# Another order for the opening stage of a Mamba, attention and expert kernel

### What is the reference?

```python
xz = x @ in_proj_w.T
xi, z = jnp.split(xz, 2, axis=-1)
xi = silu(causal_conv(xi, conv_w) + conv_b)             # 4 taps
dt, Bm, Cm = split(xi @ x_proj_w.T)                     # 8, 16 and 16 columns
dt = softplus(dt @ dt_w.T + dt_b)
dA = exp(dt[..., None] * -exp(A_log))                   # 16 states for each of 256 channels
dBu = (dt * xi)[..., None] * Bm
h = dA * h + dBu                                        # a scan along 32 tokens
y = (sum(h * C) + xi * D) * silu(z)
out = y @ out_w.T
```

### What does the change do?

- The group norm's statistics are taken from the PSUM banks of the transposed x, and ScalarE, not VectorE, copies these to SBUF. ScalarE also moves the bias vector and the first two blocks of `w_conv`, and loads its tables by hand.
- The transposes of all weights but one stand ahead of the first convolution on TensorE; the group norm's two small products have a bank of their own area.
- Unit 0's x half 1 and dt half 0 go through `u_ps`, its z through `y_ps`; unit 1's x half 1 and one of the two products for `w_out` go through `y_ps` too.
- Unit 0's SiLU reads PSUM, by halves, and its softplus is made by halves: half 0 is finished by VectorE, half 1 by GpSimd (`prep_half`). Step 0 waits for half 0 alone.
- Unit 0's z, its SiLU, unit 1's x and `w_out` are emptied by ScalarE within steps 0 and 1.

```diff
 def fill_numbers():
-    order = [("x", 0, 0), ("x", 0, 1), ("z", 0, 0), ("z", 0, 1), ("dbl", 0, 0), ("dt", 0, 0), ("dt", 0, 1),
-             ("x", 1, 0), ("x", 1, 1)]
+    order = [("x", 0, 0), ("dbl", 0, 0), ("dt", 0, 1), ("x", 1, 0), ("w_out", 1, 0)]
...
@@ GpSimd
-            prep(0)
+            def prep_half():
+                pool.wait_ge(ln_done, 1)
+                pool.wait_ge(xi_done, 1)
+                pool.tensor_tensor(dt[:, 0, 1, :], dt[:, 0, 1, :], u[:, 0, 1, :], ALU.add).then_inc(dt_sum, 1)
+                pool.wait_ge(dt_sum, 1)
+                pool.wait_ge(dt00_ready, 1)
+                pool.tensor_tensor(u[:, 0, 1, :], dt[:, 0, 1, :], xi[:, 0, 1, :], ALU.mult).then_inc(u_done, 1)
+                pool.wait_ge(u_done, 1)
+                pool.memset(dt[:, 0, 1, :].rearrange("p (n t) -> p n t", t=L)[:, :, 0:1], FAR).then_inc(dt_ready, 1)
+            prep_half()
...
@@ ScalarE
+            act.preload_act_table_set("sqrt_and_others")
+            for i in range(4):
+                act.wait_ge(x_counted, i + 1)
+                act.activation(xT[:, CH * i:CH * i + CH], set_bank(i)[:, :], ACT.Copy).then_inc(x_out, 1)
+            act.wait_ge(set_filled, 5)
+            act.activation(vec[:, :], set_bank(4)[:, 0:ROWS], ACT.Copy).then_inc(set_act, 1)
...
-            for d in range(ND):
-                empty_x(0, d)
-            for d in range(ND):
-                empty_z(0, d)
-            silu(0)
+            act.wait_ge(fill, FILL["x", 0, 0])
+            act.activation(xi[:, 0, 0, :], work[:, :], ACT.Silu, bias=vec_bias(ROW_CB[0], 0)).then_inc(emptied, 1)
+            act.wait_ge(x01_filled, 1)
+            act.activation(xi[:, 0, 1, :], u_ps[:, :], ACT.Silu, bias=vec_bias(ROW_CB[0], 1)).then_inc(xi_done, 1)
+            act.preload_act_table_set("natural_log_exp_and_others")
             empty_rows(0)
-            for d in range(ND):
-                empty_dt(0, d)
-            softplus(0)
-            for d in range(ND):
-                empty_x(1, d)
-            copy_u(0, 0)
+            act.wait_ge(dt00_filled, 1)
+            act.activation(dt[:, 0, 0, :], u_ps[:, :], ACT.Relu, bias=vec_bias(ROW_DTB[0], 0)).then_inc(relu00_done, 1)
+            act.activation(u[:, 0, 0, :], u_ps[:, :], ACT.Abs, bias=vec_bias(ROW_DTB[0], 0)).then_inc(dt00_out, 1)
+            act.wait_ge(dt00_out, 1)
+            act.activation(u[:, 0, 0, :], u[:, 0, 0, :], ACT.Exp, scale=-1.0).then_inc(e00_done, 1)
+            act.wait_ge(e00_done, 1)
+            act.activation(u[:, 0, 0, :], u[:, 0, 0, :], ACT.Ln, bias=1.0).then_inc(ln00_done, 1)
+            act.wait_ge(fill, FILL["dt", 0, 1])
+            act.activation(dt[:, 0, 1, :], work[:, :], ACT.Relu, bias=vec_bias(ROW_DTB[0], 1)).then_inc(abs_done, 2)
+            act.activation(u[:, 0, 1, :], work[:, :], ACT.Abs, bias=vec_bias(ROW_DTB[0], 1)).then_inc(emptied, 1)
+            act.wait_ge(u00_done, 1)
+            act.activation(u_ps[:, :], u[:, 0, 0, :], ACT.Copy).then_inc(u_copied, 1)
+            act.wait_ge(emptied, FILL["dt", 0, 1])
+            act.activation(u[:, 0, 1, :], u[:, 0, 1, :], ACT.Exp, scale=-1.0).then_inc(e_done, 1)
+            act.wait_ge(e_done, 1)
+            act.wait_ge(abs_done, 2)
+            act.activation(u[:, 0, 1, :], u[:, 0, 1, :], ACT.Ln, bias=1.0).then_inc(ln_done, 1)
             act.wait_ge(decay_ready, 2)
-            act.wait_ge(set_dve, 12)
+            act.wait_ge(set_dve, 7)
             for n in range(UNITS):
                 for j in range(8):
                     exps(8 * n + j)
                     more = n + 1 < UNITS
+                    if (n, j) == (0, 0):
+                        act.wait_ge(z_filled, 2)
+                        act.activation(zs[:, 0, 1, :], y_ps[1][:, :], ACT.Copy).then_inc(z01_out, 1)
+                        empty_x(1, 0)
+                    if (n, j) == (0, 1):
+                        act.wait_ge(x11_filled, 1)
+                        act.activation(xi[:, 1, 1, :], y_ps[1][:, :], ACT.Identity, bias=vec_bias(ROW_CB[0], 1)).then_inc(x11_out, 1)
+                        act.wait_ge(w_out_filled, 1)
+                        act.activation(w_out[:, 0, :, :, :].rearrange("p r d c -> p (r d c)"), y_ps[0][:, :],
+                                       ACT.Copy).then_inc(w_out_made, 1)
...
@@ VectorE
             for i in range(4):
-                dve.tensor_copy(xT[:, CH * i:CH * i + CH], bank_of(i)[:, :]).then_inc(x_out, 1)
-            for i in range(4):
-                dve.wait_ge(x_out, i + 1)
-                dve.bn_stats(gn[:, 6 * i:6 * i + 6], xT[:, CH * i:CH * i + CH]).then_inc(dve_step, 1)
+                dve.bn_stats(gn[:, 6 * i:6 * i + 6], bank_of(i)[:, :]).then_inc(x_counted, 1)
...
+            dve.wait_ge(ln00_done, 1)
+            dve.wait_ge(relu00_done, 1)
+            dve.tensor_tensor(dt[:, 0, 0, :], dt[:, 0, 0, :], u[:, 0, 0, :], ALU.add).then_inc(sum00_done, 1)
...
+            dve.tensor_tensor(u[:, 0, 0, :], dt[:, 0, 0, :], xi[:, 0, 0, :], ALU.mult).then_inc(u00_done, 1)
+            dve.wait_ge(u00_done, 1)
+            dve.memset(dt[:, 0, 0, :].rearrange("p (n t) -> p n t", t=L)[:, :, 0:1], FAR).then_inc(dt00_ready, 1)
+            dve.wait_ge(z_filled, 1)
+            dve.tensor_copy(zs[:, 0, 0, :], y_ps[0][:, :]).then_inc(z00_out, 1)
...
@@ TensorE, behind the group norm's products
+            turn(7, [(64 * (ND * m + d), xp_rows[:, m, P * d:P * d + P]) for m in range(NV) for d in range(ND)])
+            turn(8, [(P * (ND * m + d), dtw_rows[:, m, d, :]) for m in range(NV) for d in range(ND)])
+            turn(9, [(P * (ND * m + d), in_rows[:, m, ND + d, :]) for m in range(NV) for d in range(ND)])
+            turn_conv(10, 1, 0)
+            turn_conv(11, 1, 1)
+            turn(12, [(C * i, fc_rows[:, C * i:C * i + C]) for i in range(4)])
...
-            pe.wait_ge(xpad_ready, 2)
-            pe.wait_ge(set_dve, 3)
+            pe.wait_ge(xpad_ready, 1)
+            pe.wait_ge(set_act, 2)
             fill_x(0, 0)
-            turn_products()
-            fill_x(0, 1)
-            pe.wait_ge(set_dve, 6)
-            fill_z(0, 0)
-            fill_z(0, 1)
-            pe.wait_ge(set_dve, 8)
-            fill_rows(0)
-            out_product()
-            fill_dt(0, 0)
-            fill_dt(0, 1)
+            pe.wait_ge(set_act, 3)
+            conv(u_ps[:, :], 0, 1).then_inc(x01_filled, 1)
+            turn(13, [(0, afc_rows)])
...
+            pe.matmul(work[0:XPR, :], w_x[:, 0, 1, :], xi[:, 0, 1, :], start=False, stop=True).then_inc(fill, 1)
+            pe.wait_ge(emptied, FILL["dbl", 0, 0])
+            pe.matmul(u_ps[:, :], dtwT[0:R, 0, 0:P], xdbl[0:R, :], start=True, stop=True).then_inc(dt00_filled, 1)
+            fill_dt(0, 1)
+            pe.wait_ge(set_dve, 5)
+            for d in range(ND):
+                pe.matmul(y_ps[d][:, :], w_z[:, 0, d, :], tokens(0, 0, 0, TAPS - 1), start=True, stop=True).then_inc(z_filled, 1)
+            fill_x(1, 0)
+            pe.wait_ge(z01_out, 1)
+            conv(y_ps[1][:, :], 1, 1).then_inc(x11_filled, 1)
+            pe.wait_ge(z00_out, 1)
+            pe.wait_ge(set_dve, 6)
+            out_product(0, y_ps[0]).then_inc(w_out_filled, 1)
+            pe.wait_ge(emptied, FILL["w_out", 1, 0] - 1)
+            out_product(1, work).then_inc(fill, 1)
```

More of the change, by code:

```diff
@@ L212, in build @@
         y_ready, final = sem("y_ready"), sem("final")
-        set_filled, set_dve, x_out = sem("set_filled"), sem("set_dve"), sem("x_out")
+        set_filled, set_dve, set_act, x_out = sem("set_filled"), sem("set_dve"), sem("set_act"), sem("x_out")
+        x_counted, gn_filled, in_landed = sem("x_counted"), sem("gn_filled"), [sem(f"in_landed{m}") for m in range(NV)]
+        x01_filled, x11_filled, x11_out = sem("x01_filled"), sem("x11_filled"), sem("x11_out")
+        dt00_filled, dt00_out = sem("dt00_filled"), sem("dt00_out")
+        z_filled, z00_out, z01_out = sem("z_filled"), sem("z00_out"), sem("z01_out")
+        e00_done, ln00_done, dt00_ready = sem("e00_done"), sem("ln00_done"), sem("dt00_ready")
+        relu00_done, sum00_done, u00_done, w_out_filled, w_out_made = (
+            sem("relu00_done"), sem("sum00_done"), sem("u00_done"), sem("w_out_filled"), sem("w_out_made"))
         dve_step, act_step = sem("dve_step"), sem("act_step")
@@ L309, in set_free @@
                 eng.wait_ge(x_out, was + 1)
[L310 to L313, removed]
+            elif 4 <= was <= 6:
+                eng.wait_ge(set_act, was - 3)
             elif was >= 0:
-                eng.wait_ge(set_dve, was - 5)
+                eng.wait_ge(set_dve, was - 6)
         @block.sync
@@ L443, in _ @@
             pool.memset(pad_row[:, C:C + 1], float(4 * T)).then_inc(pad_made, 1)
-            pool.wait_ge(s_conv, 16 * 2 * NV)
             for m in range(NV):
+                pool.wait_ge(in_landed[m], 16 * 2)
                 for d in range(ND):
@@ L451, in _ @@
```

(117 more changed lines are left out.)

8 lines of the change are left out of this document (6 added, 2 removed).

### What did one profiled run look like?

One profiled execution on the slowest core, in us unless ns is written; L12 is line 12 of the kernel. 1 busy time (PEld: TensorE's weight loads), 2 busy tenths in 40 slices (PEclk: granted clock), 3 DMA queues, 4 the chain that ended last, 5 costly groups with the idle time before them and its releaser, 6 DMA issues.

```text
span 1041.5 us, 9517 instructions
## 1 busy us (share of the span) xinstructions
PE 875.9 (84%) x2560; PEld 417.7 (40%) x2560; DVE 917.1 (88%) x862; ACT 632.3 (61%) x1055; POOL 879.3 (84%) x333
## 2 busy tenths in 40 slices
PE   5748888988898889888988898889988778669993
PEld 3313333433343334333433343334333333469982
DVE  6179999999999999999999999999999999755573
ACT  1455757675667566756675758475847444558872
POOL 3059999999999999999999999999999995367542
PEclk8879998999899999999999999999999898659997
DMA  3345356565657474756565353535355622023322
GB/s 90 141 185 196 132 199 171 202 169 203 173 198 178 193 204 188 189 191 180 202 169 204 135 208 134 206 130 202 124 206 199 234 75 74 22 61 86 112 82 82
DMA packets 60313, 164.83 MB, mean 158 GB/s; under 512 B 6772, under 2 KB 38788, under 8 KB 43876
## 3 DMA queue, kind: packets, MB, share of 16 engines
q1 hardware_dynamic: 57108, 159.02, 46.1%
q0 software_dynamic: 2496, 5.13, 1.4%
q10 hardware_dynamic: 656, 0.07, 0.0%
HBM read 147.46 MB, written 16.74 MB: 158 GB/s over the span
## 4 chain that ended last, share of the span: by engine, by line
DVE 36%; POOL 21%; issue 19%; PE 16%; ACT 6%; DMA 1%; DVEq 1%; POOLq 0%; SPq 0%; ACTq 0%
DVE ring L877 24%; POOL ring L487 12%; DVE ring L862 8%; PE da_ps L1397 3%; POOL dt L464 3%; POOL ring L478 3%; PE y_ps L1405 3%; POOL u L467 3%; PE y_ps L1257 2%; PE work L1207 2%; ACT da_ps L658 1%; DVE b_rep L1126 1%; ACT L605 1%; ACT L609 1%; ACT xi L605 1%
## 5 line engine op out<-in xcount | busy, mean ns | idle before, releaser
L487 POOL TENSOR_TENSOR ring<-ring,c_rep 128x2048 f32<-128x2048 f32 x127 | 572.4, 4531 | 27.4 <-DVE ring L877 27.2
L877 DVE TENSOR_TENSOR_SCAN ring<-da_ps,ring 128x1024 f32<-128x1024 f32 x256 | 570.9, 2272 | 5.3 <-ACT da_ps L658 5.3
L1257 PE MATMUL y_ps<-ring,ident 128*128 128x512 f32 x1024 | 485.6, 621 | 69.9 <-POOL ring L487 69.9
L658 ACT ACTIVATE da_ps<-dt,decay 128x512 f32<-128x512 f32 x512 | 330.1, 681 | 164.7 <-DVE ring L877 164.0
L1257 PEld LDWEIGHTS y_ps<-ring,ident 128*128 128x128 f32 x1024 | 197.3, 198 | 347.9 <-issue 233.8
L862 DVE TENSOR_TENSOR ring<-u_ps,b_rep 128x2048 f32<-128x2048 f32 x96 | 217.9, 2270 | 28.1 <-ACT u_ps L635 14.7
L1207 PE MATMUL work<-xpad,w_conv 128*128 128x512 f32 x256 | 128.3, 647 | 22.4 <-ACT xi L595 20.8
L478 POOL TENSOR_TENSOR ring<-u,b_rep 128x2048 f32<-128x2048 f32 x32 | 145.3, 4540 | 0.0
L1207 PEld LDWEIGHTS work<-xpad,w_conv 128*128 128x128 f32 x256 | 51.1, 205 | 95.8 <-issue 64.0
L551 POOL DMA_INDIRECT y_rows<-ring,idx_i x46 | 44.7, 973 | 37.3 <-DVE ring L1117 32.8
L785 ACT ACTIVATE ring<-da_ps,ring 128x128 f32<-128x128 f32 x184 | 52.6, 368 | 20.6 <-PE da_ps L1397 20.6
(11 more groups left out here) (220 smaller groups left out, 664.7 us busy)
## 6 DMA issues: line engine op xcount, KB each, us to landing
b_rep<-bc_rows SPq DMA_DIRECT2D x64, 1024.0 KB, 4.7
c_rep<-bc_rows SPq DMA_DIRECT2D x64, 1024.0 KB, 4.8
slot_rows<-pad_row SPq DMA_DIRECT2D x8, 1161.0 KB, 13.1
ring<-slot_rows SPq DMA_DIRECT2D x46, 64.5 KB
xpad<-in_L_ffn_W_dram SPq DMA_DIRECT2D x1, 2048.0 KB, 11.5
c_rep<-y_rows SPq DMA_DIRECT2D x8, 256.0 KB, 3.5
bc_rows<-xdbl SPq DMA_DIRECT2D x16, 64.0 KB, 3.0
out_dram<-b_rep SPq DMA_DIRECT2D x4, 256.0 KB
```

The source lines that it names most:

```text
L487: pool.tensor_tensor(ring[:, step % RING, :], ring[:, step % RING, :], c_rep[:, g, :], ALU.mult).then_inc(cmul_done, 1)
L658: act.activation(da_ps[:, CH * (2 * p + i):CH * (2 * p + i) + CH], dt[:, n % 2, d, :], ACT.Exp, scale=decay[:, place(n)[0], d, s:s + 1]).t ...
L877: dve.tensor_tensor_scan(h, a, h, 0.0, ALU.mult, ALU.add).then_inc(scan_done, 1)
L1257: ins = pe.matmul(y_ps[d][:, :], ident[:, :], ring[:, step % RING, CH * i:CH * i + CH], start=False, stop=(SG * g + i == S - 1))
```

### What were the times without the change?

| | before |
|---|---|
| median of 3 runs | 1043.34 us (1040.04 to 1045.26) |
| the profiled execution, its span | 1043.23 us, 1041.5 us |
| busy: PE, DVE, ACT, POOL | 84%, 88%, 61%, 84% |
| x landed, first transposes | 7.38 us |
| ScalarE's copy of the x projection of unit 0 ends | 40.63 us |
| first product with B on VectorE begins | 59.68 us |
| first scan begins | 64.09 us |
| first product with C on GpSimd begins | 68.69 us |
| four matmuls of the x projection, two for each half | 2.75 us |
| one ScalarE table load | 1.28 us |
| SiLU of 128x1024, a move of 128x512 on ScalarE | 1.06 us, 0.60 to 0.69 us |

### What was predicted before the run?

With VectorE and GpSimd full in the loop, only the serial opening could shrink: 1, 8.8 and 12.5 us, about 22.3, less 2.4 given back on ScalarE. Net 1043.3 - 19.9 = 1023.4 us; predicted 1023, range 1015 to 1031.

### Did it help?

Run time went down by 2.2%.

The changed kernel takes 1020.63 us, median of four runs (1020.41 to 1021.47), against 1043.86 us (1040.04 to 1045.26) for the kernel before: a ratio of 0.9778, 95% interval 0.9762 to 0.9793, or 23.2 us less. The profiled execution took 1020.62 us, its span 1018.8 us (1041.5 before).

The account below looks back on a forecast made before the run.

Parts of the forecast that it names:

- a steady step gives nothing: Inside the loop: VectorE and GpSimd are both full, 633.55 and 635.71 of 650 us, so no gain per steady step.
- The first part: Opening up to the first convolution: it starts near 20.8 us instead of 21.75, 1 us off.
- statistics that no longer wait for the copies: Group norm in the opening: its four statistics stop waiting for the copies, about 2.3 us off.
- the price of the transposes: TensorE before the first convolution: 24 transposes now stand ahead of it, at 3.12/13 us each 5.8 us.
- The second part: First convolution to the end of the x projection's copy: about 10 us instead of 18.9, 8.8 us off.
- The third part: x projection's copy to the first product with B: 19.0 us before, now some 6.5, 12.5 us off.
- the softplus's own links: Between projection copy and loop: dt halves, exponential, logarithm and two GpSimd passes of 2.35 us; half a softplus takes some 6 us.
- what is left would be set by the broadcast of B: Start of the loop: eight 1 MB blocks at 426 GB/s, the first landing some 6.5 us behind the projection's copy.
- The loss at ScalarE: Steps 0 and 1: two table loads, two SiLUs and five moves make step 2 wait about 2.4 us for its exponentials.
- GpSimd was to be 2 us late in step 0: Step 0: the last B block lands near 43.5, leaving GpSimd about 2 us late, which its idle time absorbs.
- The net gain: Whole kernel: the loop starts about 22.3 us earlier, some is given back in its first steps, net 19.9 us off.

### Why the prediction came out as it did

The kernel was forecast at 1023 us and took 1020.6. The main cause of the gain: before its loop of 128 steps the kernel has one serial chain of work, from x through group norm, convolution, SiLU, x projection and softplus to the first product with B, with VectorE, one of the two engines that fill the loop, idle behind it for 14.7 us; the change cut this chain from 59.68 to 35.83 us, and the loop, which is as full as before, starts that much earlier and ends 21.2 us earlier. Three of the changes were put back one at a time into the changed kernel, and each cost 5.3 to 8.0 us at the start of the loop.

The chain of what ended last, kernel before, from the x projection on (start us, us, what) (`L1220`), with the products for `w_out` (`L1191`), dt (`L1226`), unit 1's x (`L1207`, `L595`) and the copy of u (`L635`).

```profile
37.25 2.75 PE work L1220 x4
40.00 2.73 PE y_ps L1191 x16
42.73 1.06 PE work L1226 x2
...
45.14 2.08 PE work L1226 x2
...
48.66 5.23 PE work L1207 x8
53.91 0.70 ACT xi L595
54.65 3.72 PE work L1207 x8
...
58.98 0.59 ACT u_ps L635
```

The same view of the kernel after, from SiLU of the second half on, with ScalarE's table load (`L706`), the projection's copy and the transfers. The last of them is B's second block, which landed at 38.3 us and let the second product, and behind it the first scan, begin; the first block had landed at 35.8.

```profile
27.00 0.69 ACT xi L705
...
27.70 1.28 ACT L706
29.00 0.60 ACT xdbl L653
...
29.61 1.61 DMA bc_rows<-xdbl
...
31.61 6.71 DMA b_rep<-bc_rows
```

Before, the softplus is not even on it from 48.5 us on: the two convolutions of unit 1's x stood between, because ScalarE, in order, moved both halves of it ahead of the copy of u, which GpSimd had had ready at 55.54. After, none of these links but the projection stands on the chain; it leaves the engines at 29.61 and goes by the rows of B through HBM.

Point by point:

- That a steady step gives nothing, and the loop moves as a block, held: from the first product of unit 1 to GpSimd's first work behind the loop it took 768.4 us before and 768.2 after.
- The first part, group norm to convolution, was forecast at 1 us and gave 1.84. It was put together from 2.3 us saved by statistics that no longer wait for the copies, less the time of 24 transposes ahead of the first convolution. The statistics did end 2.3 us earlier (the next step began at 11.83, not 14.13), but the group norm's last product began only 1.9 us earlier (14.87, not 16.77): three small VectorE operations between them took 0.24 to 0.32 us instead of 0.16. The term that was off more is the price of the transposes, taken as 0.24 us each, or 5.8 us; they took 4.6 us on the chain, 0.19 each. Eight of 128x128 took 0.21 each, eight others were smaller at the one side or the other, and the last four went by in 0.6 us. This part was not put back alone, and it is the least certain: in the six kernels of the experiments, with the same code up to there, the first convolution began 0.9 us earlier to 0.3 later than in the changed one.
- The second part, convolution to the end of the x projection's copy, was forecast at 8.8 us and gave 18.88 - 9.68 = 9.2. With unit 0's x and z put back through one bank and SiLU put back to SBUF behind them, 8.0 us of it were gone, and the kernel took 1026.9 us. Some 1.3 us of these came with a slower TensorE clock in the x projection (3.34 us at a granted clock of 0.57, 2.07 at 1.00).
- The third part, that copy to the first product with B, was forecast at 12.5 us and gave 19.05 - 6.24 = 12.8. Two causes were shown, which the forecast did not tell apart: the softplus by halves (with it whole again the loop began 5.3 us later and the kernel took 1025.1 us) and unit 1's x behind the copy of u (with it ahead again, 7.2 us and 1027.7 us). Each was put back alone into the changed kernel, so they need not add up: in the kernel before, with its slower softplus, the copy of u waited some 3.4 us for unit 1's x (55.54 to 58.98). Two more stand in the trace and were not put back alone: the products for `w_out`, which held the first product of dt until 2.0 us behind the projection's copy (now under 0.1), and TensorE's clock (below). The forecast named only the softplus's own links, which ended at 55.54; that the copy of u then waited for the next unit's convolutions was no term of it. Its sum came out all the same, because it was a difference of two ends, 19.0 and 6.5, and not a sum of links: here the number was better than the mechanism.
- That what is left would be set by the broadcast of B held: the first block landed 6.2 us behind the copy (6.5 forecast), and VectorE waited for it, but only just: u had been ready for some 0.3 us, so a faster transfer alone would give no more than that before u sets the start. The Trainium skill, in "DMA: Bandwidth & Descriptors", section "Where 436 GB/s comes from", gives 435 GB/s as the ceiling of the 16 ports into SBUF. With the 426 GB/s measured in the last 11.6 us before the loop of the kernel before, the trace agrees: these blocks moved within some 2% of it. The same section says that for transfers between HBM and SBUF the HBM side, at about 358 GB/s, is the limit; these blocks came from HBM at 426, so there the trace does not agree, and the measurement decides.
- The loss at ScalarE, whose work put off from the opening now stands in the first steps, was forecast at 2.4 us in step 2, and VectorE waited 2.38 there; in all the first unit lost 48.25 - 45.44 = 2.8 us, with 0.23 us more in waiting for B's second block. Two table loads and one SiLU stood in step 1 before the change too; new there are three moves and z's SiLU, 2.9 us by their own durations. That the cause is the load on ScalarE in step 1 was shown: with the moves of `w_out` put into step 0 the wait was 1.47 us and the unit took 47.3 us, and with most of z's SiLU left out too, 0.62 and 46.5 us.
- GpSimd was to be 2 us late in step 0, with B's fourth block landing near 43.5. It landed at 40.9: GpSimd waited 1.3 us for it, and then 0.5 us for a block of C, so that its first product with C began 5.3 us behind the first scan instead of 4.6. The size was off; no loss behind it shows.
- The net gain was forecast at 19.9 us and came to 21.2 at the end of the loop: 1.5 more in the three parts, 0.4 less by the larger loss, and 0.15 by the loop itself. The further 1.5 us of the profiled span lie behind the loop, in code that the change left alone. From GpSimd's first work there to the end it took 168.0 and 166.5 us before and after, but 164.9 to 168.4 in the six kernels of the experiments, whose code there is the same. So I read this part as scatter. It went with TensorE's clock: in the two stretches of 20 us that begin 20 us behind that point, 0.59 and 0.50 were granted where it took 168.4 us, 0.67 and 0.55 in the changed kernel (166.5), and 0.64 and 0.59 where it took 164.9. That the clock is the cause was not shown.

### What carries over to other kernels?

Where a full loop stands behind a serial opening, follow the chain before the loop link by link and ask of each in-order engine what it does ahead of the one thing that the loop waits for: here two convolutions and moves for the next unit, which nobody needed yet, cost 7.2 us in the changed kernel. Work put off into the first steps is only free where its engine idles and where no other engine waits for its result; two moves of `w_out` cost 0.9 us in step 1, nothing that shows in step 0, and a new wait of 2.8 us behind step 2. When the engines' part of such a chain is cut far enough, look for the transfer that runs beside it, as it then sets the start.

### What did the runs show of the hardware?

TensorE was granted another clock in the opening after the change. The windows table of the kernel before and, in the second fence, of the one after (window, length, busy of PE, PEld, DVE, ACT and POOL, granted clock, DMA share, GB/s):

```profile
11.00:21.70 10.70, 5.45 (x25) 5.02 (x25) 8.70 (x21) 1.74 (x3) 6.09 (x19) 0.68 0.03 6
21.70:40.60 18.90, 14.15 (x40) 5.69 (x41) 3.50 (x7) 7.70 (x9) 0.22 (x1) 0.93 0.00 0
40.60:59.70 19.10, 15.04 (x37) 6.60 (x36) 2.95 (x6) 6.66 (x11) 8.79 (x4) 0.80 0.89 362
```

```profile
11.00:19.90 8.90, 7.94 (x38) 6.71 (x38) 6.84 (x17) 5.29 (x9) 5.11 (x15) 1.00 0.02 4
19.90:29.60 9.70, 9.01 (x23) 3.36 (x21) 3.55 (x7) 3.25 (x4) 0.00 (x0) 1.00 0.00 0
29.60:35.80 6.20, 5.11 (x11) 2.01 (x12) 2.06 (x4) 4.61 (x8) 0.00 (x0) 1.00 0.64 225
```

After, the table shows the upper level of 2.4 GHz (1.00) up to the loop; before, parts of each stretch ran at 1.2 GHz (0.50). There TensorE had no matmul from 11.0 to 15.3 us and was granted 0.50 from 15.3 to 20.2; it was busy for 2.23 of the 6.80 us from 30.4 on, and was granted 0.53 from 38 to 40; and it was busy for 1.18 of the 2.50 us from 42.6 on, and was granted 0.50 from 45.1 to 51. On the chain before, a convolution took 5.23 us where the next took 3.72, and a product for dt 2.08 where its twin took 1.06: together 2.5 us. So some of the third part's 12.8 us is clock; how much of the kernel's gain it makes was not isolated. Behind the first convolution it goes with the order of the work: with unit 0's x and z put back through one bank, TensorE was busy for 2.23 of the 4.70 us from 28.0 on and was then granted 0.57.

The first stretch is another matter, as the 1.00 there does not fit the durations. From 13.3 to 14.9 us the four 128x128 transposes of the changed kernel took 0.43 us each by their records, and 0.28 in the six kernels of the experiments, all at a table value of 0.92 to 1.00. From 14.9 to 17.9 us they took 0.42, as in the kernel before at 0.50 and in the six kernels at 0.50. So these transposes seem to have run at the lower level after as well, and the clock is no reason for their low price. In all six kernels of the experiments 0.50 was granted from 16 to 18 us, and the 24 transposes took 4.2 to 4.9 us on the chain. In the changed kernel with the whole softplus the first convolution took 4.27 us instead of 3.61.

A change of ScalarE's table took 1.28 us and no more. In the chain of the kernel after, the SiLU ends at 27.69, the load runs from 27.70 and the next activation begins at 29.00. The Trainium skill, in "ScalarE: Activation LUTs", section "What ACT_TABLE_LOAD costs", adds a drain of about 1.38 us to each change, 2.66 in all; here the trace does not agree, and the measurement decides.

The opening's own scatter was larger than I had thought: in the seven profiled kernels that share the new code up to there, the first convolution began between 19.01 and 20.17 us. A difference of under 1 us between two of them at the start of the loop means nothing unless it is taken from a point behind that.
